# A graph layer and a routed feed-forward layer on one core: the start re-ordered, statistics moved forward, pads and weights spread over the transfer queue

## The chip, the cores and the metric

The kernel runs on one core of one Trainium2 chip. The metric is the device time of the whole program in microseconds (us). Three runs of the kernel before gave 534.66, 533.95 and 534.15 us, median 534.15 us.

## The reference

The input `x` is 32 graphs of 256 nodes with 128 features, so 8192 rows. One adjacency matrix (256 x 256) serves all graphs.

```python
h = matmul(x, W);  s1 = h @ a1;  s2 = h @ a2            # x = layernorm(input)
e = leaky_relu(s1[:, :, None] + s2[:, None, :], 0.2)
attention = softmax(where(adj > 0, e, NEG_BIG), axis=-1)
x = input + elu(matmul(attention, h))
logits = layernorm(x) @ Wr + br                          # 64 experts
top2, index = top_k(logits, 2);  gates = softmax(top2)
out = x + sum over the two experts of gate * (relu(xn @ W1[e] + b1[e]) @ W2[e] + b2[e])
```

## The kernel before, in words

The program has three stages. **Stage 1** goes through the 32 graphs in a software pipeline. One graph g is at a different point on each engine. PE (TensorE) transposes x, projects it with the centred weights, makes the scores, transposes the probabilities, attends and makes the router's logits. ACT (ScalarE) copies and takes exponentials. DVE (VectorE) finds row extremes (`top_score`), takes statistics with `bn_stats` and `bn_aggr`, adds the residual, finds the two best experts, and works out the place of each row (`own_ranks`, `places`, `place_words`). POOL (GpSimd) then issues four indirect transfers for each graph (line 409), which scatter the normalised rows by expert into DRAM: graphs 0 to 15 into `early_rows`, graphs 16 to 31 into `late_rows`. A step n on DVE holds `top_score(n)`, the residual of graph n-2, the top experts of graph n-4 and the places of graph n-5. The order in a step is written out by hand in the loop over n at the end of each engine's block.

The first layer norm needs mean and variance of each x tile ahead of its graph. For graphs 0 to 5 they come from `head_stats` and `head_mom`, for graph n+4 from `x_stats` (line 618) in step n, n from 2 to 27, and two `bn_aggr` in `moments` (line 661). What DVE does before step 0: constants, centring the weights (588), `head_stats(0)`, the mask, three bf16 parts of the router's bias (603 to 609), a copy of `b1` (611). PE's first projection (942) waits for all of it.

**The hand-over** ends stage 1. DVE turns the counts into a plan of 192 tiles of 128 rows (lines 795 to 854). **Stage 2** runs these tiles: SP loads a tile's rows, PE transposes it and multiplies it with that expert's weights, DVE adds `b2` (905), and POOL scatters the result (417). **Stage 3** reads the results back, weighs them and writes the output.

SP issues nearly all large transfers, in this order: x in three pieces (306), `pads_a` and `pads_b` (310), which write 4224 KB each of neutral rows ahead of each expert's region, then eight parts of W1 (315) and W2 (318), each released by a count of attended graphs (`o_done`). After graph 15 is scattered it issues 64 copies (328), which move the unfilled rest of each expert's early tile to its late region. Then come `b2` in two pieces (334), and the tiles' rows (358 or 361). `b2` goes over the memory that stage 1 used (`b2b`), so its pieces wait until that is free. DVE waits for W1 and PE for W2 ahead of stage 2, and DVE waits for `b2` ahead of its first line 905.

## Time and profile before

| | |
|---|---|
| median of three runs | 534.15 us |
| profiled execution | 534.54 us |
| its span, first to last instruction | 532.1 us |
| PE busy | 397.9 us (75%) |
| DVE busy | 410.9 us (77%) |
| ACT busy | 270.4 us (51%) |
| POOL busy | 320.7 us (60%) |
| chain that ended last | DVE 39%, issue 21%, DMA 14%, PE 8% |

The profiled execution lies 2.4 us over its span. In the profile POOL is busy only while it issues an indirect transfer, and "issue" is time in which an engine waited for nothing that the profile shows. The shares are means over stages with different limits, so each stage is read by itself.

### The profile page before, as it was taken

To read this page: it belongs to the slowest core of one execution; us is meant where nothing else is said; L and a number is where in the kernel's file an instruction comes from. 1 tells how busy PE (TensorE), PEld (TensorE's weight loads), DVE (VectorE), ACT (ScalarE), POOL (GpSimd) and SP (SyncE) were. 2 spreads that over 40 slices of the span, in tenths; PEclk is the share of its full clock that TensorE was granted. 3 is DMA by queue.
4 is the path that set the end of the run, shared out by engine and by line. 5 is a ranking of instruction groups with operands and counts; after the bars stand their busy time and mean duration, and the time that the engine had idled before them with its cause. 6 is when DMAs were issued, how large, how long until landed. Compare 5 with 4: busy or idle time off the path is not lost.

```text
span 532.1 us, 14138 instructions
## 1 busy us (share of the span) xinstructions
PE 397.9 (75%) x3154; PEld 357.1 (67%) x3155; DVE 410.9 (77%) x2177; ACT 270.4 (51%) x838; POOL 320.7 (60%) x343
## 2 busy tenths in 40 slices
PE   2799989888988975277988888888988889892000
PEld 1688877777877853077878878887878788781000
DVE  4379999999899986666777768777767677681897
ACT  1498878787778860033545444444535455450000
POOL 1006777776677777426777777777677777775000
PEclk9999999999899975578999999999989999996555
DMA  8999999981344546623333333333333332221997
GB/s 240 269 237 244 276 339 335 343 268 48 90 113 111 123 112 218 209 63 85 98 91 99 99 93 87 99 98 88 91 85 98 84 92 66 51 47 33 353 348 214
DMA packets 102709, 81.64 MB, mean 153 GB/s; under 512 B 11337, under 2 KB 95514, under 8 KB 102418
## 3 DMA queue, kind: packets, MB, share of 16 engines
q1 hardware_dynamic: 91248, 63.72, 46.6%
q0 software_dynamic: 10240, 17.09, 9.9%
q10 hardware_dynamic: 1186, 0.43, 0.4%
q8 instruction: 14, 0.23, 0.2%
q14 instruction: 21, 0.17, 0.1%
HBM read 51.28 MB, written 38.40 MB: 169 GB/s over the span
## 4 chain that ended last, share of the span: by engine, by line
DVE 39%; issue 21%; DMA 14%; PE 8%; DVEq 7%; POOL 7%; ACT 2%; POOLq 1%; ACTq 1%; SPq 0%
DMA expert_results<-tok,dest 10%; DVEq L253 5%; POOL expert_results L417 4%; DVE b2b L624 3%; DVE x_all L917 3%; DVE x_all L922 3%; POOL late_rows L409 3%; DVE stats L650 2%; DVE b2b L705 2%; DVE b2b L637 2%; PE bank L1079 2%; DVE b2b L723 2%; DVE wide L870 2%; DVE tok L905 2%; DVE stats_x L618 2%
## 5 line engine op out<-in xcount | busy, mean ns | idle before, releaser
L417 POOL DMA_INDIRECT expert_results<-tok,dest x192 | 189.6, 987 | 78.5 <-issue 58.5
L1079 PE MATMUL bank<-wide 128*128 128x128 f32 x768 | 126.0, 288 | 28.9 <-DVE wide L870 28.9
L1079 PEld LDWEIGHTS bank<-wide 128*128 128x128 f32 x768 | 103.6, 196 | 36.2 <-DVE wide L870 35.0
L1097 PE MATMUL bank<-w,wide 128*128 x768 | 122.3, 283 | 5.5 <-issue 5.1
L1097 PEld LDWEIGHTS bank<-w,wide 128*128 128x128 f32 x768 | 102.7, 195 | 11.0 <-issue 11.0
L547 ACT ACTIVATE wide<-bank,rden 128x128 f32<-128x128 f32 x192 | 59.9, 363 | 87.0 <-PE bank L1079 81.1
L409 POOL DMA_INDIRECT early_rows<-tok,dest x64 | 65.5, 1024 | 62.4 <-DVE dest L734 47.8
L547 ACT ACTIVATE wide<-bank,negmax 128x128 f32<-128x128 f32 x192 | 60.0, 363 | 60.4 <-PE bank L1079 60.4
L409 POOL DMA_INDIRECT late_rows<-tok,dest x64 | 63.5, 993 | 25.7 <-issue 14.9
L905 DVE TENSOR_TENSOR tok<-bank,b2b 128x128 f32<-128x128 f32 x192 | 55.3, 288 | 29.9 <-DMA expert_results<-tok,dest 27.4
L862 DVE COPY wide<-bank 128x128 f32<-128x128 f32 x192 | 54.7, 285 | 13.2 <-PE bank L1072 6.5
L870 DVE COPY wide<-w1b 128x256 f32 x192 | 64.4, 335 | 0.3 <-issue 0.3
L865 DVE SCALAR_TENSOR_TENSOR dest<-tok,cole 128x1 uint32<-128x1 f32 x192 | 40.5, 211 | 30.8 <-issue 30.8
L1072 PE MATMUL bank<-ident,tok 128*128 128x128 f32 x192 | 54.6, 284 | 4.4 <-DMA tok<-early_rows 3.9
L969 PE MATMUL bank<-b2b 128*128 128x130 f32 x256 | 37.6, 293 | 1.3 <-ACT b2b L482 1.3
L951 PEld LDWEIGHTS bank<-ident,b2b 128*128 128x128 f32 x256 | 36.2, 204 | 1.5
L951 PE MATMUL bank<-ident,b2b 128*128 128x128 f32 x256 | 36.2, 288 | 0.0
L969 PEld LDWEIGHTS bank<-b2b 128*128 128x128 f32 x256 | 32.9, 201 | 2.1 <-ACT b2b L482 2.1
L1072 PEld LDWEIGHTS bank<-ident,tok 128*128 128x128 f32 x192 | 27.9, 145 | 8.1 <-issue 4.6
L488 ACT ACTIVATE b2b<-bank,rden 128x128 f32<-128x128 f32 x64 | 20.1, 366 | 24.8 <-DVE rden L632 24.6
L624 DVE CUSTOM_DVE_ANT_0 b2b<-bank,b2b 128x256 f32<-128x256 f32 x64 | 24.4, 418 | 6.8 <-ACT b2b L468 6.5
L475 ACT ACTIVATE b2b<-b2b,negmax 128x256 f32<-128x256 f32 x64 | 29.3, 520 | 0.2 <-DVE negmax L624 0.2
(165 smaller groups left out, 692.9 us busy)
## 6 DMA issues: line engine op xcount, KB each, us to landing
tok<-late_rows SPq DMA_DIRECT2D x130, 66.0 KB
w1b<-L_ffn_W SPq DMA_DIRECT2D x8, 1024.0 KB
w<-L_ffn_W SPq DMA_DIRECT2D x16, 512.0 KB
w1b<-expert_results SPq DMA_DIRECT2D x8, 1024.0 KB, 11.9
early_rows<-b2b SPq DMA_DIRECT2D x1, 4224.0 KB, 35.9
late_rows<-b2b SPq DMA_DIRECT2D x1, 4224.0 KB, 44.2
late_rows<-early_rows SPq DMA_DIRECT2D x64, 66.0 KB
out<-x_all SPq DMA_DIRECT2D x8, 512.0 KB, 5.9
```

The lines of the kernel that those rows point to most:

```text
L409: pool.indirect_dma_start(out=xs_a if g < MID else xs_b, out_offset=bass.IndirectOffsetOnAxis(ap=dest[q][:, TOPK * i + k:TOPK * i + k + 1] ...
L417: pool.indirect_dma_start(out=ys, out_offset=bass.IndirectOffsetOnAxis(ap=ydest[k], axis=0), in_=yout[k % NB], in_offset=None, bounds_chec ...
L547: ins = nc.scalar.activation(hT[q][:, c, :], f_h[q][:, c, :], ACT.Relu, bias=bias[k % NB][:, c:c + 1])
L862: nc.vector.tensor_copy(xT[k % 2], f_xT[k % 2])
L865: nc.vector.scalar_tensor_tensor(out=ydest[k % UN], in0=xin[k % NB][:, D + 1:D + 2], scalar=cole[:, bass.ds(e, 1)], in1=xin[k % NB][:, D:D ...
L870: nc.vector.tensor_copy(wbuf[k % 2], w1b[:, bass.ds(e, 1), 0:HID]).then_inc(fed[k % NB], 1)
L905: nc.vector.tensor_tensor(yout[k % NB], f_y[k % NB], b2b[:, bass.ds(e[k] * D, D)], ALU.add).then_inc(y_done[k % NB], 1)
L951: ins = mm(ps_z[:, i, j * P:(j + 1) * P], h[g % NH][:, j, 3 + D:4 + D].to_broadcast([P, P]), ident[:, :], **more)
L969: ins = mm(ps_o[:, i, :], pT[g % 2][:, j, i * P:(i + 1) * P], h[g % NH][:, j, 0:HE], start=(j == 0), stop=(j == GT - 1))
L1072: nc.tensor.transpose(f_xT[k % 2], xin[k % NB][:, 0:D], ident[:, :]).then_inc(x_turned[k % NB], 1)
L1079: ins = mm(f_h[q][:, c, :], wbuf[q][:, c * P:(c + 1) * P], xT[q], start=True, stop=True)
L1097: ins = mm(f_y[k % NB], hT[k % 2][:, c, :], w2[:, bass.ds(e[k], 1), c, :], start=(c == 0), stop=(c == HC - 1))
```

## The change

The change has five parts.

1. **Start.** SP loads the first two pieces of x (12 tiles), then `a`, the router's weights, bias and `b1`. It waits for the adjacency matrix, which ACT issues right behind W. Only then does it load the other 16 and 36 tiles of x. The weights are centred by one product with `centre` (identity minus 1/128) for W and one for its transpose, in place of product, subtraction and transpose. The router's bias and `b1` are prepared in step 1, and the first projection waits for W, `a` and x alone.
2. **Dummy products.** PE does 6, 2, 3 and 6 extra bf16 products of 256 columns between its first tasks (`keep_warm`).
3. **Statistics of x.** `X_EARLY = (2, 2, 3, 3, 2)`: steps 0 to 4 take those of two, two, three, three and two graphs (6 to 17), each later step those of one, so that the last is in step 18. `mom` has a place for each graph. The statistics of graphs 2 to 5 go ahead of step 0.
4. **Pads.** `pads_a` is issued when all of x has landed, `pads_b` when 16 graphs are attended.
5. **Weights.** Six of the eight parts of W1 and W2 are released at other counts of attended graphs, and the last two parts are issued behind the 64 copies, ahead of `b2`.

SP's queue from the copies on, before (`w1b`, `w` are W1 and W2 in on-chip memory, `b2b` is the memory that receives `b2`, `tok<-` is a tile of rows for stage 2):

```order
L325 UNCONDITIONAL_BRANCH [waits scattered1,scattered2,scattered0,scattered3,pads_out,left_done]
...
L328 DMA late_rows<-early_rows 16x1056
L325 REGISTER_ALU
L325 COMPARE_AND_BRANCH
L334 DMA b2b<-L_ffn_b 128x3610 [waits o_done]
L334 DMA b2b<-L_ffn_b 128x4582 [waits dest_done,counted,gate_sub,x1_done,lg_done]
L253 TENSOR_LOAD tile_r [waits scattered3,table,scattered2,copied,scattered1,scattered0]
```

The same place of SP in the changed kernel:

```order
L350 UNCONDITIONAL_BRANCH [waits scattered1,scattered2,scattered0,scattered3,pads_out,left_done]
...
L353 DMA late_rows<-early_rows 16x1056
L350 REGISTER_ALU
L350 COMPARE_AND_BRANCH
L314 DMA w1b<-L_ffn_W 128x8x256
L319 DMA w<-L_ffn_W 128x8x128 x2
L314 DMA w1b<-L_ffn_W 128x8x256
L319 DMA w<-L_ffn_W 128x8x128 x2
L363 DMA b2b<-L_ffn_b 128x3610 [waits o_done]
L363 DMA b2b<-L_ffn_b 128x4582 [waits dest_done,counted,gate_sub,x1_done,lg_done]
L256 TENSOR_LOAD tile_r [waits scattered3,table,scattered2,copied,scattered1,scattered0]
```

Six transfers of weights now stand between the copies and `b2`, and so ahead of the loads of the first tiles.

DVE in step 2, before, from the probabilities' `minus_elu` of graph 0 (637) to the statistics of its residual (650); the ISA rows are `top_score(2)`:

```order
L637 SCALAR_TENSOR_TENSOR b2b<-bank,rden,b2b 128x128 [waits um_done]
L637 SCALAR_TENSOR_TENSOR b2b<-bank,rden,b2b 128x128
L624 ISA b2b,negmax<-bank,b2b 128x256 [waits relu_done]
...
L618 BN_STATS stats_x<-x_all 128x6 [waits x_in2]
L618 BN_STATS stats_x<-x_all 128x6
L644 TENSOR_TENSOR x_all<-x_all,b2b 128x256 [waits elu_done]
L632 RECIPROCAL rden<-bank 128x4 [waits o_done]
L650 BN_STATS stats<-x_all 128x6 [waits x1_done]
```

The same step of DVE in the changed kernel (the reciprocal is now line 672):

```order
L648 BN_STATS b2b<-x_all 128x6 [waits x_in2]
L648 BN_STATS b2b<-x_all 128x6
L684 TENSOR_TENSOR x_all<-x_all,b2b 128x256 [waits elu_done]
L654 BN_AGGR mom<-b2b 128x2 [waits xstats_done]
L654 BN_AGGR mom<-b2b 128x2
L648 BN_STATS b2b<-x_all 128x6 [waits x_in2]
L648 BN_STATS b2b<-x_all 128x6
L654 BN_AGGR mom<-b2b 128x2 [waits xstats_done]
L654 BN_AGGR mom<-b2b 128x2
...
L672 RECIPROCAL rden<-bank 128x4 [waits o_done]
L690 BN_STATS stats<-x_all 128x6 [waits x1_done]
```

Three graphs' statistics (one such group of four rows is left out) stand ahead of the reciprocal, on which ACT's next exponential and then its next `above` wait.

```diff
-FILLS = 7 + 2 * NH
+FILLS = 6 + 2 * NH
-X_TILES = (0, 4, 12, NT)
+W1_AT, W2_AT, PADS_B_AT = (1, 3, 6, 8, 11, 13), (2, 5, 7, 10, 12, 15), MID
+X_TILES = (0, 4, 12, 28, NT)
+X_EARLY = (2, 2, 3, 3, 2)
+WARM = (6, 2, 3, 6)
...
         def _(sp):
-            for q, (first, last) in enumerate(zip(X_TILES, X_TILES[1:])):
-                sp.dma_start(x_all[:, first:last, :], x_v[:, first:last, :]).then_inc(x_in[q], 16)
-            sp.wait_ge(fill_done, FILLS)
-            for pads in (pads_a, pads_b):
-                sp.dma_start(pads, pad[:, None, :].to_broadcast([P, NE, ROW])).then_inc(pads_out, 16)
-            for q in range(W_PARTS):
-                sp.wait_ge(o_done, 2 * q + 1)
...
-                sp.wait_ge(o_done, 2 * q + 2)
...
+            load_x(0)
+            load_x(1)
+                sp.dma_start(a_sb[:, :], a.rearrange("(t f) o -> f (t o)", t=2)).then_inc(a_in, 16)
+            sp.dma_start(wr_sb, Wr).then_inc(route_in, 16)
+            sp.dma_start(br_sb, br.rearrange("(o e) -> o e", o=1)).then_inc(route_in, 16)
+            sp.dma_start(b1_sb, b1).then_inc(b1_in, 16)
+            sp.wait_ge(adj_in, 16 * GT)
+            load_x(2)
+            load_x(3)
+            sp.wait_ge(fill_done, FILLS)
+            sp.wait_ge(x_in[-1], 16)
+            load_pads(pads_a)
+            for q in range(len(W1_AT)):
+                sp.wait_ge(o_done, W1_AT[q])
+                load_w1(q)
+                sp.wait_ge(o_done, W2_AT[q])
+                load_w2(q)
+            sp.wait_ge(o_done, PADS_B_AT)
+            load_pads(pads_b)
             sp.wait_ge(left_done, 1)
             sp.wait_ge(pads_out, 32)
...
+            for q in range(len(W1_AT), W_PARTS):
+                load_w1(q)
+                load_w2(q)
             b2_flat = b2.rearrange("e d -> (e d)")
...
         def _(dve):
-            dve.wait_ge(wm_ps, 1)
-            nc.vector.tensor_tensor(w_sb[:, 0:D], w_sb[:, 0:D], ps_wm, ALU.subtract).then_inc(wc_done, 1)
             head_stats(0)
-            dve.wait_ge(wT_ps, 1)
+            dve.wait_ge(w_ps, 1)
             nc.vector.tensor_copy(wT, ps_wT).then_inc(wT_sb, 1)
+            nc.vector.tensor_copy(w_sb[:, 0:D], ps_wm).then_inc(w_done, 1)
...
+            head_stats(1)
+            head_mom(1)
...
+            def x_of_step(n):
+                first = AHEAD_1 + (sum(X_EARLY[:n]) + max(n - len(X_EARLY), 0))
+                return [g for g in range(first, first + (X_EARLY[n] if n < len(X_EARLY) else 1)) if g < NG]
...
                 if n == 0:
-                    head_stats(1)
-                    head_mom(1)
-                if n >= 2 and live(n + 4):
-                    x_stats(n + 4)
+                    head_rstd(1)
+                if n == 1:
+                    route_bias()
+                if x_of_step(n):
+                    x_moments(x_of_step(n)[0])
                 if live(n - 2):
                     residual(n - 2)
+                if x_of_step(n):
+                    x_sums(x_of_step(n)[0])
+                for g in x_of_step(n)[1:]:
+                    x_moments(g)
+                    x_sums(g)
...
         def _(pe):
+            def keep_warm(products):
+                for _ in range(products):
+                    mm(bank[4][:, 0:2 * P], before[:, :], ident[:, :].bitcast(BF16), start=True, stop=True)
+            pe.wait_ge(consts, 3)
+            keep_warm(WARM[0])
+            pe.wait_ge(w_in, 16)
+            mm(ps_wT, w_sb[:, 0:D], centre, start=True, stop=True)
+            mm(ps_wm, centre, w_sb[:, 0:D], start=True, stop=True).then_inc(w_ps, 1)
             turn_x(0)
+            keep_warm(WARM[1])
+            pe.wait_ge(wT_sb, 1)
+            pe.wait_ge(a_in, 16)
             mm(ps_wa, wT, a_sb[:, :], start=True, stop=True).then_inc(wa_ps, 1)
+            keep_warm(WARM[2])
+            pe.wait_ge(w_done, 1)
             pe.wait_ge(wa_done, 2)
...
+                if n == 2:
+                    pe.wait_ge(consts, 7)
+                    pe.wait_ge(fill_done, FILLS)
+                    keep_warm(WARM[3])
+                    pe.wait_ge(mask_done, 1)
```

## Rows read from the trace of the kernel before

**Rows 1.** Chain of waits, the start: start us, us, what

```profile
4.41 8.28 DMA b2b<-L_ffn_br
```

**Rows 2.** Timeline, start of stage 1: start, length, engine, line, operation, count, idle before

```profile
10.89 0.43 DVE L598 TENSOR_SCALAR tok<-tok 128x512 f32<-128x512 int32 x1 [1.56 <-DMA tok<-adj]
16.80 0.61 PE L948 MATMUL bank<-b2b,identb 128*128 128x512 bf16 x1 [0.99 <-ACT b2b L460]
17.20 1.91 PE L951 MATMUL bank<-ident,b2b 128*128 128x128 f32 x8
20.15 0.42 DVE L624 CUSTOM_DVE_ANT_0 b2b<-bank,b2b 128x256 f32<-128x256 f32 x1 [6.23 <-ACT b2b L468]
24.63 0.42 DVE L624 CUSTOM_DVE_ANT_0 b2b<-bank,b2b 128x256 f32<-128x256 f32 x1 [0.28 <-ACT b2b L468]
27.33 1.05 PE L951 MATMUL bank<-ident,b2b 128*128 128x128 f32 x8
42.29 0.17 DVE L734 CAST dest<-destf 128x4 uint32<-128x4 f32 x1
```

**Rows 3.** Windows of VectorE: stretch, its length, busy (instructions), PEclk, DMA share, GB/s

```profile
20.15:42.36 22.21, 16.74 (x97) 1.00 1.24 243
174.00:179.04 5.04, 5.00 (x29) 1.00 0.48 122
```

**Rows 4.** Timeline of GpSimd, stage 1: scatters of rows, same columns

```profile
42.75 1.12 POOL L409 DMA_INDIRECT early_rows<-tok,dest  x1 [40.11 <-DVE dest L734]
129.59 0.96 POOL L409 DMA_INDIRECT early_rows<-tok,dest  x1 [0.30 <-issue]
167.70 0.96 POOL L409 DMA_INDIRECT late_rows<-tok,dest  x1 [0.53 <-DVE dest L734]
173.24 0.96 POOL L409 DMA_INDIRECT late_rows<-tok,dest  x1 [0.53 <-DVE dest L734]
188.53 0.96 POOL L409 DMA_INDIRECT late_rows<-tok,dest  x1 [0.31 <-DVE dest L734]
218.79 0.95 POOL L409 DMA_INDIRECT late_rows<-tok,dest  x1 [0.30 <-issue]
```

**Rows 5.** Timeline of SyncE's transfers: start, time in issuing, line, count

```profile
15.82 16.66 SPq L310 DMA_DIRECT2D late_rows<-b2b  x1
134.48 67.86 SPq L328 DMA_DIRECT2D late_rows<-early_rows  x64
202.56 13.59 SPq L334 DMA_DIRECT2D b2b<-L_ffn_b  x2
226.36 0.36 SPq L358 DMA_DIRECT2D tok<-early_rows  x1
```

**Rows 6.** DMA issues of the page: queue, count, KB (1024 bytes) each, us from issue to landing

```profile
w1b<-L_ffn_W SPq DMA_DIRECT2D x8, 1024.0 KB
w<-L_ffn_W SPq DMA_DIRECT2D x16, 512.0 KB
early_rows<-b2b SPq DMA_DIRECT2D x1, 4224.0 KB, 35.9
late_rows<-b2b SPq DMA_DIRECT2D x1, 4224.0 KB, 44.2
b2b<-L_ffn_b SPq DMA_DIRECT2D x1, 2291.0 KB, 9.3
b2b<-L_ffn_b SPq DMA_DIRECT2D x1, 1805.0 KB, 8.5
```

**Rows 7.** Windows: PE, PEld, DVE, ACT, POOL busy, PEclk, DMA share, GB/s

```profile
116.00:120.00 4.00, 3.38 (x34) 2.84 (x32) 3.97 (x26) 3.05 (x9) 2.87 (x3) 1.00 0.27 89
120.00:124.00 4.00, 3.38 (x33) 3.15 (x33) 4.00 (x24) 3.10 (x12) 3.12 (x3) 1.00 0.18 55
206.00:208.00 2.00, 0.39 (x5) 0.39 (x6) 2.00 (x13) 0.00 (x0) 1.70 (x2) 0.50 0.96 385
```

**Rows 8.** Timeline, first tile of stage 2, same columns as rows 2

```profile
228.30 0.45 PE L1072 MATMUL bank<-ident,tok 128*128 128x128 f32 x1 [3.92 <-DMA tok<-early_rows]
```

More of the change, by code:

```diff
@@ L101, in build @@
         onesb = early(P, dt=BF16)
-        mean_w = early(P)
+        centre = early(P)
         ones1 = early(P, parts=1)
@@ L111, in build @@
         stats_h = early(HT, 6)
+        stats_x = [early(GT, 6) for _ in range(2)]
         mom_h = early(HT, 2)
@@ L129, in build @@
         eps = sb("eps", [P, 1])
-        stats_x = [sb(f"stats_x{i}", [P, GT, 6]) for i in range(2)]
         stats_1 = [sb(f"stats_1{i}", [P, GT, 6]) for i in range(2)]
-        mom = [sb(f"mom{i}", [P, 2, GT, 2]) for i in range(2)]
+        mom = sb("mom", [P, NG, 2, GT, 2])
         logv = [sb(f"logv{i}", [P, 2, GT]) for i in range(2)]
@@ L187, in build @@
         ps_wm = bank[6][:, 128:256]
[L188 to L189 removed]
+        ps_wT = bank[3][:, 0:P]
+        ps_wa = bank[2][:, 0:2]
         ps_b1 = bank[7][:, 0:HC * NE]
@@ L319, in _, with load_pads @@
                       .then_inc(w2_in, 16)
+            def load_pads(pads):
+                sp.dma_start(pads, pad[:, None, :].to_broadcast([P, NE, ROW])).then_inc(pads_out, 16)
+            load_x(0)
+            load_x(1)
+            with nc.allow_non_contiguous_dma(reason="256 words of a vector, laid on the partitions"):
+                sp.dma_start(a_sb[:, :], a.rearrange("(t f) o -> f (t o)", t=2)).then_inc(a_in, 16)
[15 more added lines that the diff above has]
+            load_pads(pads_b)
             sp.wait_ge(left_done, 1)
@@ L429, in _ @@
             act.dma_start(w_sb[:, 0:D], W).then_inc(w_in, 16)
-            with nc.allow_non_contiguous_dma(reason="256 words of a vector, laid on the partitions"):
-                act.dma_start(a_sb[:, :], a.rearrange("(t f) o -> f (t o)", t=2)).then_inc(w_in, 16)
             for i in range(GT):
@@ L619, in x_stats, with x_sums @@
                 ins.then_inc(xstats_done, 1)
+            def x_sums(g):
+                dve.wait_ge(xstats_done, g - AHEAD_1 + 1)
+                for i in range(GT):
+                    ins = nc.vector.bn_aggr(mom[:, g - AHEAD_1, 1, i, :], stats_x[g % 2][:, i, :])
+                ins.then_inc(xmom_done, 1)
+            def x_of_step(n):
+                first = AHEAD_1 + (sum(X_EARLY[:n]) + max(n - len(X_EARLY), 0))
+                return [g for g in range(first, first + (X_EARLY[n] if n < len(X_EARLY) else 1)) if g < NG]
             def top_score(g):
@@ L654, in moments @@
                 dve.wait_ge(x1stats_done, g + 1)
-                wait_past(dve, log_done, g - 1)
                 for i in range(GT):
-                    ins = nc.vector.bn_aggr(mom[g % 2][:, 0, i, :], stats_1[g % 2][:, i, :])
-                if live(g + AHEAD_1):
-                    dve.wait_ge(xstats_done, g + 1)
-                    for i in range(GT):
-                        ins = nc.vector.bn_aggr(mom[g % 2][:, 1, i, :], stats_x[(g + AHEAD_1) % 2][:, i, :])
+                    ins = nc.vector.bn_aggr(mom[:, g, 0, i, :], stats_1[g % 2][:, i, :])
                 ins.then_inc(mom_done, 1)
@@ new lines, in _, with route_setup @@
+            pe.wait_ge(w_done, 1)
+            pe.wait_ge(wa_done, 2)
+            def route_setup():
+                pe.wait_ge(b1_in, 16)
+                for c in range(HC):
+                    ins = nc.tensor.transpose(ps_b1[:, c * NE:(c + 1) * NE], b1_sb[:, c * P:(c + 1) * P],
+                                              ident[0:NE, 0:NE])
+                ins.then_inc(b1_ps, 1)
+                pe.wait_ge(iota_done, 6)
+                mm(ps_rank, ones1, starts_a[:, None, :].to_broadcast([1, GT, NE]), start=True, stop=True)
```

97 lines of the change are left out of this document (43 added, 54 removed).

## The prediction

> **What bounds the kernel now.** I read the page for the shape, then the chain of waits, the timelines of the start and of the hand-over, and last SP's transfers, since the change re-orders these. The reader is to see four limits, one after the other.
>
> The start is a wait for small loads: in the chain the router's bias takes 8.28 us to land [rows 1], and the first scores are multiplied only at 16.80, so that DVE's first `top_score` is at 20.15 [rows 2]. From then to the first finished places at 42.29 DVE is busy 16.74 of 22.2 us [rows 2, 3]: there are some 5.5 us of pauses, and no more, in which statistics can hide. After that DVE is the bound: one graph takes 5.54 us with x statistics (POOL at 167.70 and 173.24) and 5.04 without, DVE busy for 5.00 of them [rows 3, 4]. POOL follows DVE closely: from 173.24 to 188.53 it needs 15.29 us for three graphs, 5.10 each, of which the waits for DVE are 0.3 [rows 4]. So stage 1 can't go much under 5.05 us a graph by either engine. Its last scatter is issued at 218.79 and SP loads the first tile at 226.36, which PE turns at 228.30 [rows 4, 5, 8]. What follows is paced by stage 2 itself and I carry it over unchanged.
>
> **The change part by part.** *Start.* Bias and `b1` no longer stand before the first projection. What the first scores then wait for is the mask. The adjacency matrix holds it until 10.89 today, with 3.3 MB of x in flight beside it [rows 2]. With only 12 tiles of x (0.8 MB) and W ahead I put its landing near 7.5, as an estimate; two passes of 0.43 us and three small operations between them end at about 9.3, and the scores come behind six dummy products at about 10.4. From scores to `top_score` is 3.35 us today (16.80 to 20.15) [rows 2]; a little less if the clock is up. So step 0 is at 13.4 and not 20.15. Bounds: 12.5, and 15.5 if the adjacency lands as late as now.
>
> *Statistics.* From step 0 to the first places DVE does 16.74 us of work. Statistics of graphs 2 to 5 leave it (moved ahead, -2.3), the bias preparation enters (+1.2), both from their lengths in the start. Nine more graphs' statistics enter. One graph costs 5.54 - 5.04 = 0.50 us where other work stands between `bn_stats` and `bn_aggr` [rows 3, 4]. Eight or nine of these stand back to back, where the second waits for the end of the first; I take 0.65, so 5.9 us. The sum is 21.5 us. Not all of it fits the pauses: in steps 1 to 4 the reciprocal is queued behind the statistics, ACT's exponential waits for the reciprocal, and ACT's next `above` and so DVE's next `top_score` wait for that. I keep 4.9 us of pause, so 26.4 us and first places at 39.8: 2.5 us earlier. Bounds: 35 to 36 with almost no pause, 42.3 if the longer steps eat the whole early start. Later the nine steps 19 to 27 are without x statistics: 9 x (5.54 - 5.05) = 4.4 us. Stage 1's compute and scatters therefore end 6.9 us earlier, bounds 4.4 to 10.5.
>
> By the Trainium skill, "TensorE: Matmul & The Clock Gate", Part 1, the array starts at 1.2 GHz and comes to 2.4 GHz after sustained work. The trace agrees: the eight score products take 1.91 us early and 1.05 later [rows 2]. By that rule the dummy products would save 0.9 us in the first scores; my sum has half of it.
>
> *Pads.* `pads_b` is issued at the 16th attended graph, some 28 us before the copies can start. In the queue today the second pads landed 44.2 us after 15.82, so at 60.0, the first at some 39: 21 us each [rows 5, 6]. It lands about 5 us ahead of need. I cost it at nothing; the cover is these 5 us.
>
> *Weights.* Here is the new wait. The 64 copies are issued by SP at its own pace, 67.86 us from 134.48 to 202.34 [rows 5], whatever the queue does. They start when graph 15 is scattered (its last issue is at 129.59 [rows 4]), and of the nine shorter steps only one lies before that. So they move by 2.5 + 0.5 = 3.0 us alone, not by 6.9, and end at 199.3. Behind them now stand a quarter of W1 and W2, 2 x 1024 + 4 x 512 KB = 4.19 MB, then `b2`, 1805 + 2291 KB = 4.19 MB, and only then the first tiles' loads. Today the first `b2` lands at 202.56 + 8.5 = 211.1, the second is issued near 215.8 and lands at about 225.1, just before the first tile is asked for at 226.36 [rows 5, 6]. The rate of the weights: 16.8 MB go from 60.0 to about 116.4 (the window 116 to 120 has a DMA share of 0.27, that of scatters alone is 0.18) [rows 7], so 297 GB/s, and 4.19 MB take 14.1 us. For `b2` I take the two landings less the start and end of a transfer: 6.2 and 8.3 us. The sum: 199.3, 1.8 until data moves, 14.1, 14.5, and 0.8 for the first tile behind it, gives 230.5 where PE's first turn is at 228.30 today [rows 8], rounded with the load's own landing: 2.3 us later. The queue's ends: 26.5 us (weights at 340 GB/s, `b2` at 385 - 55 = 330 GB/s [rows 7], hardly any start) to 34.1 us (both `b2` at their whole 8.5 and 9.3), against 31.2 taken.
>
> The Trainium skill, "DMA: Bandwidth & Descriptors", section "Queues, rings and completion order", says that on each DMA engine the descriptors of a queue are consumed in ring order, while completion is not in order. The two pads, landing one after the other, agree with the first half. By the second half a tile could land before the last of `b2`, by what one engine lags behind another; no run here shows how much.
>
> *The sum.* 534.54 + 2.3 = 536.8 for a profiled execution. The one of before lies 0.39 us above the median of its runs, so 536.5. The gains of 6.9 us at POOL and DVE turn into a wait at SP's queue.
>
> **The rivals.** *The queue doesn't hold the hand-over* (the other side). If the tiles' loads come past the backlog, the first turn goes with the scatters, 6.9 us earlier. Then `b2` is what is late: DVE needs it some 6.5 us after the first turn, so at 227.9, and it lands near 230. The gain is 4.5 to 5 us: 529.7; without that wait, 527.3. For it: SP stands idle at 202 to 215 today, so the queue has slack, and rates over 330 GB/s are seen [rows 7]. Against it: 8.4 MB must go through after 199.3, which needs 25 us at 330 GB/s, so until 224 at least, where the scatters would allow 219.5.
>
> *Gain and wait cancel.* The same mechanism, but the first places come 5 us earlier, or the queue needs 29 us: the first tile is then within 1 us of today, 534.2. For it speaks that 5.5 us of pauses are there [rows 3]; against it the reciprocal's place.
>
> *`pads_b` holds the copies.* The wait for both pads stands before the copies. If weights released at counts 11 to 15 are still in the queue, `pads_b` lands after 131; from that point on each microsecond costs one at the end. With 3 us: 539.5. Against it: 12.6 MB of weights at 297 GB/s are 42 us, and there are over 55 for them.
>
> **How the numbers follow.** Two changes of under 0.2% (1.07 us) can't be told from none; faster is below 533.1, slower above 535.2. The forecast has 0.60 (own range 535 to 539; 0.08 of it within the bound). Cancelling has 0.20 (0.08 of it faster, 0.12 same). The queue not holding has 0.12, pads 0.08. So faster 0.20, same 0.20, slower 0.60. The range 532.5 to 540 leaves out most of the first rival and the far end of the last.
>
> **What would show it.** In the profile after: `top_score` first at 13 to 14; first scatter near 40.2; POOL's pace 5.05 from graph 14 on, its last scatter near 212. DVE's plan done near 218. SP: copies start near 131.5 and end near 199.3, six weight transfers right behind; the second `b2` lands near 230; PE's first turn of a tile at 230 to 231, ended by the DMA of the tile, which has been issued some 10 us before. It is wrong if the tile lands within 2 us of its issue, or if `b2` has landed by 225. Wrong in the start if DVE's first places are before 38 or after 42.

## The result: 0.5% faster, where slower was forecast

| | before | after |
|---|---|---|
| median | 534.36 us (20 runs, 530.06 to 535.59) | 531.03 us (20 runs, 528.26 to 534.16) |
| ratio, 95% interval | | 0.9949, 0.9929 to 0.9968 |
| profiled execution | 534.54 us | 528.26 us |
| its span | 532.1 us | 526.1 us |
| DVE, PE busy | 410.9, 397.9 us | 410.8, 392.9 us |

The forecast was 536.5 us in a range from 532.5 to 540, and the time is below it. The profiled execution of after is the fastest of its 20 and lies 2.8 us under their median, that of before 0.4 us over the first three's. So the two profiles are 6.3 us apart where the medians are 3.3. The steps below are read from the profiles, the worth of a change from the medians; where the steps of an execution at after's median lie, no profile shows.

The start of stage 1 in the profile after, VectorE's (DVE's) timeline: start, length, engine, line, operation, count, idle time before and what ended it. The last row of the fence is a window: stretch, length, busy time and count, PEclk, DMA share, GB/s.

```profile
13.24 0.42 DVE L664 CUSTOM_DVE_ANT_0 b2b<-bank,b2b 128x256 f32<-128x256 f32 x1 [2.04 <-ACT b2b L491]
38.14 0.17 DVE L769 CAST dest<-destf 128x4 uint32<-128x4 f32 x1
13.24:38.22 24.98, 20.78 (x123) 1.00 1.02 236
```

`top_score` comes at 13.24 instead of 20.15, the first places at 38.14 instead of 42.29 [rows 2]. Of the 6.9 us gained at the head 4.15 are left at the first places, because DVE now has 20.78 us of work between them, not 16.74, and its pauses there shrink only from 5.5 to 4.2 us [rows 3].

GpSimd's (POOL's) scatters, same columns as the timeline:

```profile
38.60 1.12 POOL L437 DMA_INDIRECT early_rows<-tok,dest  x1 [36.12 <-DVE dest L769]
126.71 0.96 POOL L437 DMA_INDIRECT late_rows<-tok,dest  x1 [1.73 <-DVE dest L769]
131.88 0.95 POOL L437 DMA_INDIRECT late_rows<-tok,dest  x1 [0.30 <-DVE dest L769]
136.94 0.95 POOL L437 DMA_INDIRECT late_rows<-tok,dest  x1 [0.30 <-DVE dest L769]
207.82 0.96 POOL L437 DMA_INDIRECT late_rows<-tok,dest  x1 [0.31 <-issue]
```

The last scatter is issued at 207.82, 10.97 us earlier than before [rows 4]. Then SyncE's transfers and TensorE's first tile of stage 2:

```profile
100.37 0.38 SPq L323 DMA_DIRECT2D late_rows<-b2b  x1
129.76 65.77 SPq L353 DMA_DIRECT2D late_rows<-early_rows  x64
195.76 0.41 SPq L314 DMA_DIRECT2D w1b<-L_ffn_W  x1
196.62 2.50 SPq L319 DMA_DIRECT2D w<-L_ffn_W  x2
206.46 3.64 SPq L363 DMA_DIRECT2D b2b<-L_ffn_b  x2
215.13 0.35 SPq L387 DMA_DIRECT2D tok<-early_rows  x1
223.65 0.66 PE L1125 MATMUL bank<-ident,tok 128*128 128x128 f32 x2 [10.23 <-DMA tok<-early_rows]
231.30 0.99 POOL L445 DMA_INDIRECT expert_results<-tok,dest  x1 [22.52 <-DVE tok L944]
```

Here is the forecast wait: the tile is issued at 215.13 and turned at 223.65, 8.5 us later; before it was 1.9 us (226.36 to 228.30, [rows 5, 8]). But the turn is 4.65 us earlier than before, where 2.3 later was forecast. What the queue carried, from the page (KB, us from issue to landing) and from windows (columns as in [rows 7]):

```profile
early_rows<-b2b SPq DMA_DIRECT2D x1, 4224.0 KB, 22.6
late_rows<-b2b SPq DMA_DIRECT2D x1, 4224.0 KB, 26.3
b2b<-L_ffn_b SPq DMA_DIRECT2D x1, 2291.0 KB, 13.6
b2b<-L_ffn_b SPq DMA_DIRECT2D x1, 1805.0 KB, 11.3
199.00:201.00 2.00, 0.95 (x4) 0.76 (x4) 0.95 (x7) 0.00 (x0) 1.70 (x2) 0.50 0.99 297
203.00:205.00 2.00, 0.93 (x6) 0.47 (x6) 1.19 (x6) 0.26 (x1) 1.69 (x2) 0.50 1.16 336
207.00:209.00 2.00, 0.27 (x2) 0.18 (x2) 1.32 (x9) 0.00 (x0) 1.48 (x2) 0.50 1.10 362
217.00:219.00 2.00, 0.00 (x0) 0.00 (x0) 0.00 (x0) 0.00 (x0) 0.00 (x0) 0.50 1.03 440
```

`b2`'s second piece is issued at 206.46 + 3.64 - 0.34 = 209.8 and lands 13.6 us later, at 223.35; the tile behind it is turned 0.3 us after that. From 215 to 221 no engine is busy at all: the core waits for this queue alone.

### The profile page after: what moved, and what is told of

Its sections match the earlier page's. It is cut to its first block, busy times and chain, and to the rows that moved or that the text cites. A ratio compares the mean times of both kernels' runs of the same rounds, so it can differ in the third digit from the quotient of the medians.

```text
span 526.1 us, 14171 instructions
## 1 busy us (share of the span) xinstructions
PE 392.9 (75%) x3172; PEld 351.4 (67%) x3173; DVE 410.8 (78%) x2178; ACT 270.5 (51%) x838; POOL 318.5 (61%) x342
## 4 chain that ended last, share of the span: by engine, by line
DVE 46%; issue 19%; DMA 15%; DVEq 7%; PE 6%; POOL 4%; ACT 1%; POOLq 1%; SPq 0%; ACTq 0%
DMA expert_results<-tok,dest 11%; DVEq L256 5%; DVE b2b L664 4%; POOL expert_results L445 4%; DVE x_all L956 3%; DVE x_all L961 3%; DVE tok L726 3%; DVE b2b L740 3%; DVE stats L690 3%; DVE b2b L677 2%; DVE tok L944 2%; DVE x_all L684 2%; DVE b2b L758 2%; DVE wide L909 2%; DVE b2b L648 2%
## 5 line engine op out<-in xcount | busy, mean ns | idle before, releaser
L1132 PEld LDWEIGHTS bank<-wide 128*128 128x128 f32 x768 | 102.1, 193 | 39.0 <-DVE wide L909 36.6
L1150 PE MATMUL bank<-w,wide 128*128 x768 | 120.9, 280 | 4.6 <-issue 4.2
L1150 PEld LDWEIGHTS bank<-w,wide 128*128 128x128 f32 x768 | 101.6, 193 | 10.1 <-issue 10.1
L573 ACT ACTIVATE wide<-bank,negmax 128x128 f32<-128x128 f32 x192 | 59.9, 363 | 65.8 <-PE bank L1132 65.8
L437 POOL DMA_INDIRECT late_rows<-tok,dest x64 | 61.9, 967 | 21.9 <-issue 14.9
L990 PEld LDWEIGHTS bank<-ident,b2b 128*128 128x128 f32 x256 | 33.8, 192 | 1.4
L990 PE MATMUL bank<-ident,b2b 128*128 128x128 f32 x256 | 33.9, 275 | 0.0
L491 ACT ACTIVATE b2b<-bank,b2b 128x256 f32<-128x256 f32 x64 | 26.3, 460 | 2.4 <-PE bank L990 2.4
## 6 DMA issues: line engine op xcount, KB each, us to landing
late_rows<-b2b SPq DMA_DIRECT2D x1, 4224.0 KB, 26.3
```

Of the source, the lines that this page charges most:

```text
L437: pool.indirect_dma_start(out=xs_a if g < MID else xs_b, out_offset=bass.IndirectOffsetOnAxis(ap=dest[q][:, TOPK * i + k:TOPK * i + k + 1] ...
L573: ins = nc.scalar.activation(hT[q][:, c, :], f_h[q][:, c, :], ACT.Relu, bias=bias[k % NB][:, c:c + 1])
L990: ins = mm(ps_z[:, i, j * P:(j + 1) * P], h[g % NH][:, j, 3 + D:4 + D].to_broadcast([P, P]), ident[:, :], **more)
L1132: ins = mm(f_h[q][:, c, :], wbuf[q][:, c * P:(c + 1) * P], xT[q], start=True, stop=True)
L1150: ins = mm(f_y[k % NB], hT[k % 2][:, c, :], w2[:, bass.ds(e[k], 1), c, :], start=(c == 0), stop=(c == HC - 1))
```

## The experiments

Twelve runs, eleven of them of edited kernels, were made in three batches; each batch had runs of the kernel before beside it (medians 534.25, 534.04 and 533.73 us), and the ratios are to those. A ratio isn't always that of the two medians: before's times fall into two groups (see the last experiment), and its median lies in the upper one. "The places" are those of the first graph, unless another is named.

**Theory T**, from the two profiles: the tile waits for the bytes that SP issued ahead of it, so weights behind the copies cost several us; the early x statistics take more from the start than they give back. **Rivals**: the wait is hidden by something that would last as long; or the early statistics are what shortens stage 1.

**All weights ahead of the second pads** (`weights_ahead`, from after):

```diff
-W1_AT, W2_AT, PADS_B_AT = (1, 3, 6, 8, 11, 13), (2, 5, 7, 10, 12, 15), MID
+W1_AT, W2_AT, PADS_B_AT = (1, 2, 3, 5, 6, 8, 9, 11), (2, 3, 4, 6, 7, 9, 10, 12), 13
```

> The changed kernel with all eight parts of W1 and W2 ahead of the second pads; nothing large but b2 stands behind the 64 copies. Theory (SyncE's queue holds the hand-over: in the changed kernel the first tile is asked for at 215.1 and turned at 223.7): the first turn comes within 2 to 3 us of its issue, so near 217, 5 to 6 us earlier than in the changed kernel; median 525 to 527, 1.0 to 1.2% under the changed kernel. Rival (b2's own two pieces or VectorE's plan bound it as well): under 2 us of gain. A second risk: the queue is full until about 124, and if the second pads land after 129 the copies start later and the gain shrinks one for one.

Measured: 522.44 us (6 runs, 521.39 to 523.89), ratio 0.9781, 0.9751 to 0.9811.

```profile
128.88 69.60 SPq L353 DMA_DIRECT2D late_rows<-early_rows  x64
198.70 6.03 SPq L363 DMA_DIRECT2D b2b<-L_ffn_b  x2
216.17 0.35 SPq L387 DMA_DIRECT2D tok<-early_rows  x1
218.14 0.45 PE L1125 MATMUL bank<-ident,tok 128*128 128x128 f32 x1 [4.73 <-DMA tok<-early_rows]
```

Issue to turn is 1.97 us again, and the turn 5.5 us earlier than in after, with the last scatter where it was (207.81), both as expected. The median gains 6.6 to 8.6 us on after's two medians (531.03, 529.08), more than the turn gains, and lies 2.6 us under the expected range; where the rest comes from isn't shown. The wait behind the copies is real: 8.5 us in after, of which some 2.0 are the load itself, and the edit takes the rest away, less 1.0 us by which the tile is now issued later.

**The same edit on the kernel before** (`late_weights_alone`: its last two parts of W1 and W2 moved behind the copies):

```diff
-            for q in range(W_PARTS):
+            for q in range(W_PARTS - 2):
...
+            for q in range(W_PARTS - 2, W_PARTS):
+                e = slice(q * NE // W_PARTS, (q + 1) * NE // W_PARTS)
+                sp.dma_start(w1b[:, e, 0:HID], W1[e].rearrange("e d n -> d e n")).then_inc(w1_in, 16)
```

(and W2's transfers with it.)

> The kernel before with one edit: the last two of eight parts of the weights go behind the 64 copies. Theory (the queue needs 28 us from the last copy to the first tile; copies end at 202.3): first turn at 230.4 in place of 228.3, so 1.5 to 3 us slower than before, about 536.5. Rival (a load can overtake, or the queue has slack): no change, within 0.5 us.

Measured: 536.19 us (12 runs), ratio 1.0047, 1.0023 to 1.0071.

```profile
135.26 66.32 SPq L328 DMA_DIRECT2D late_rows<-early_rows  x64
211.88 5.40 SPq L341 DMA_DIRECT2D b2b<-L_ffn_b  x2
225.44 0.36 SPq L365 DMA_DIRECT2D tok<-early_rows  x1
231.25 0.66 PE L1079 MATMUL bank<-ident,tok 128*128 128x128 f32 x2 [7.67 <-DMA tok<-early_rows]
```

The moved weights alone make the kernel before slower by 0.2 to 0.7%, as expected: the turn is 5.8 us after the issue and 2.95 us later than [rows 8]. From the copies' end (201.58) to the turn it is 29.7 us, where the forecast's queue had 31.2 and after's has 28.1.

**The early statistics taken out** (`old_x_stats`, from after):

```diff
-X_EARLY = (2, 2, 3, 3, 2)
+X_EARLY = (0, 0, 1, 1, 1)
```

> The changed kernel with x statistics in the steps of the kernel before (graph n+4 in step n from 2 on). Theory (the queue bounds the hand-over, only what moves the start of the copies counts): first places some 2 us earlier than in the changed kernel (less work ahead of them), one long step more ahead of the copies (+0.5): the copies start 1 to 2 us earlier, the last scatter comes 2 to 3 us later, and the time is 1 to 1.5 us below the changed kernel. Rival (the shorter steps 19 to 27 are what pays): 2 to 4 us slower than the changed kernel.

Measured: 524.14 us (6 runs), ratio 0.9816, 0.9786 to 0.9845: 5 to 7 us *better* than with them. From `top_score` at 12.97 to the places DVE's window and rows read:

```profile
12.97:33.73 20.76, 15.46 (x87) 1.00 0.98 245
33.65 0.17 DVE L769 CAST dest<-destf 128x4 uint32<-128x4 f32 x1
```

Against after the busy time is 5.32 us less (15.46 and 20.78), the pauses 1.1 us more (5.30 and 4.20): the statistics went next to the pauses, not into them. The places come 4.5 us earlier, at 33.65. With them in the early steps the nine late steps save 0.41 us each (5.46 and 5.05 from one graph's places to the next), but for the long one at the middle of stage 1 (6.74 and 6.69). So 3.2 us come back of 4.5 up to the places of graph 23 (160.50 here, 161.77 in after). The last scatter is 2.2 us earlier without them, but 0.8 of that is in the steps from graph 27 to 29, whose length differs from profile to profile (see the last experiment). The copies, which come ahead of most of the late steps, start 5.0 us earlier (124.77), take 1.5 us longer, and the turn is 3.4 us earlier (220.25).

**Both, in steps** (`weights_ahead_x21`): all weights ahead and `X_EARLY = (2, 1, 1, 1, 1)`.

> All weights ahead of the second pads, and x statistics taken early for two graphs in step 0 and for one in every later step (18 fewer instructions ahead of the first places). Theory (with the queue clear, stage 1's last scatter bounds the hand-over, and early statistics cost more in steps 1 to 4 than they fill): first places at 34 to 35.5 against 38.2, last scatter at 204.5 to 206 against 207.8, median 520 to 521.5, 1 to 2 us under weights_ahead (522.4). Rival (taking them early is what makes stage 1 short): last scatter over 208, median over 523.

Measured: 520.64 us (7 runs), ratio 0.9773, 0.9722 to 0.9824; places 34.57, last scatter 207.14, turn 217.72, against 218.14 in `weights_ahead`. Median and places are as expected; the last scatter is 1.1 us behind the expected range, and the turn gains only 0.4 us. With six graphs early the places are 0.9 us later than with three (33.65 in `old_x_stats`); the other six of the twelve cost 3.7 us more (38.23 in `weights_ahead`). The price is not in the first few.

**No dummy products** (`no_dummies`: `WARM = (0, 0, 0, 0)` in after, which leaves out TensorE products whose results nobody reads).

> The changed kernel without its 17 dummy products. Theory: the start is then at 1.2 GHz until the first scores at least; first places 0.5 to 2 us later than the 38.1 of the changed kernel, time 0.5 to 2 us more. Rival (VectorE's work hides the slow clock): within 0.5 us.

Measured: 533.35 us (12 runs), ratio 1.0002, 0.9973 to 1.0031. TensorE's first scores of after, then of this kernel:

```profile
11.08 1.25 PE L990 MATMUL bank<-ident,b2b 128*128 128x128 f32 x8
```

```profile
11.09 1.92 PE L990 MATMUL bank<-ident,b2b 128*128 128x128 f32 x8
```

They start at the same time and take 0.67 us more here; `top_score` is at 13.91, and the places are at 41.03 instead of 38.14. So 0.67 us at the head become 2.9 at the places. In the windows of both TensorE goes on at different speed (after, then this kernel):

```profile
14.00:18.00 4.00, 2.68 (x21) 2.42 (x22) 2.61 (x19) 3.37 (x10) 0.00 (x0) 1.00 1.05 291
```

```profile
14.00:18.00 4.00, 3.00 (x13) 2.46 (x13) 2.37 (x15) 1.98 (x7) 0.00 (x0) 1.00 1.04 288
```

21 products in 2.68 us beside 13 in 3.00, both under a granted clock of 1.00. The second graph's eight score products take 1.05 us in after (at 15.09) and 1.92 here (at 17.11). The turn is at 229.65, 6.0 us later than in after. The forecast put some half a microsecond on the dummies, and the expectation at most 2 us; the median is 2.3 us over 531.03 and 4.3 over 529.08. Without the dummies the changed kernel isn't faster than the kernel before, as far as these runs can tell.

**After, once more** (`after_again`, unchanged, in the second batch):

> The changed kernel once more, for a second profile: its first profiled execution (528.3) was the fastest of 20, whose median is 531.0. Theory (SyncE's queue holds the hand-over): whatever varies, the first turn of a tile follows the end of the 64 copies by 27 to 29 us, and a slower execution shows a later end of the copies, whose length was 65.8 to 69.6 us in the profiles so far. Rival: the difference lies in stage 2, after the first scatter of a result.

Measured: 529.08 us (10 runs), ratio 0.9943, 0.9903 to 0.9983: the result holds. Its copies start at 128.36 and are 67.66 us long, after's at 129.76 and 65.77, so they end within 0.5 us of each other, and the turn is at 223.54 and 223.65, here 27.5 us behind that end, as expected. The profiled execution took 527.57 us, again less than the median, so what is longer in a slower execution stays open.

**The start alone** (`start_alone`): after without early statistics, both pads right behind x, all eight parts of the weights spread over the attended graphs 1 to 16, none behind the copies.

```diff
-W1_AT, W2_AT, PADS_B_AT = (1, 3, 6, 8, 11, 13), (2, 5, 7, 10, 12, 15), MID
+W1_AT, W2_AT, PADS_B_AT = (1, 3, 5, 7, 9, 11, 13, 15), (2, 4, 6, 8, 10, 12, 14, 16), MID
-X_EARLY = (2, 2, 3, 3, 2)
+X_EARLY = (0, 0, 1, 1, 1)
...
-            sp.wait_ge(x_in[-1], 16)
             load_pads(pads_a)
+            load_pads(pads_b)
...
-            sp.wait_ge(o_done, PADS_B_AT)
-            load_pads(pads_b)
```

> The start of the changed kernel alone (ordered transfers, weights centred in one product, dummy products, bias in step 1); x statistics, both pads and all weights in the order and at the counts of the kernel before. Theory: first places at 33.7 to 34.5 as in old_x_stats, last scatter near 206, no weights behind the copies, so the first turn near 216: median 520.5 to 522.5. Rival (spreading pads and weights is worth something by itself, the pads' 8.4 MB beside the first steps slow them): first places after 36, over 525.

Measured: 519.68 us (6 runs, 518.46 to 520.80), ratio 0.9764, 0.9713 to 0.9815, 0.8 us under the expected range. Places 33.30, last scatter 205.85, and

```profile
124.46 68.93 SPq L351 DMA_DIRECT2D late_rows<-early_rows  x64
213.16 0.35 SPq L385 DMA_DIRECT2D tok<-early_rows  x1
215.13 0.45 PE L1123 MATMUL bank<-ident,tok 128*128 128x128 f32 x1 [3.67 <-DMA tok<-early_rows]
```

This keeps the new order at the start, the centred product and the dummies, with the weights spread but not late. It beats before by 2.4% by the ratio (14.4 us, or 2.7%, by the medians) and after by 9.4 to 11.3 us: the late weights and pads and the early statistics took back 65 to 78% of what the rest had brought.

**The first four tiles from ScalarE's queue** (`tiles_by_act`, from after), so that they don't stand behind SP's transfers in one queue:

```diff
+                    if first and k < NB:
+                        continue
...
+            row = words_of(mybir.EngineType.Activation, tile_r[0:1, 0:NB], NE * (REG_A + REG_B) - P)
+            for k in range(NB):
...
+                    act.dma_start(xin[k], xs_a[bass.ds(within(r, 0, NE * REG_A - P), P), :]).then_inc(xin_in[k], 16)
```

> The changed kernel with the loads of the first four tiles issued by ScalarE, on its own queue; all else of the queue of SyncE stays as it is. Theory (a load on SyncE's queue stands behind 8.4 MB): the tiles land 2 us after their issue, first turn at 217 to 218 in place of 223.7; then b2, which lands at 223.4, is what VectorE waits for before its first line 944; first scatter of a result at 226 to 228 in place of 231.3, so 3 to 5 us less. Rival (all queues share the engines and the bandwidth is what is short): first turn after 221, less than 1.5 us gained.

Measured: 529.25 us (10 runs), ratio 0.9931, 0.9894 to 0.9968, the same as after. The theory falls, the rival of the expectation holds.

```profile
208.25 3.38 SPq L363 DMA_DIRECT2D b2b<-L_ffn_b  x2
215.42 0.36 ACTq L587 DMA_DIRECT2D tok<-early_rows  x1
225.28 0.66 PE L1140 MATMUL bank<-ident,tok 128*128 128x128 f32 x2 [12.07 <-DMA tok<-early_rows]
b2b<-L_ffn_b SPq DMA_DIRECT2D x1, 2291.0 KB, 13.7
```

Another queue doesn't help: 66 KB issued at 215.42 are there at 225.3, again 0.3 us after `b2`'s second piece (211.3 + 13.7). The trace's records of single DMA packets show why. The tiles' packets, of 528 bytes, begin only at 218.85, when those of `b2`'s first piece are over (why not earlier, the trace doesn't say). Until 223.0 they go one for one with packets of `b2`'s second piece, which have 18328 bytes: 9 to 13 of the tiles' and 8 to 13 of `b2`'s in each half microsecond. A tile and the piece have 128 packets each, so at one for one the first tile is through when the piece is. It gets half of the turns and 3% of the bytes. Behind `b2`, 149 and 115 of the tiles' packets go in half a microsecond. What holds the tile is not its place in SP's queue but the large packets of the transfer under way.

**The tiles ahead of `b2`'s second piece** (`tiles_before_b2`, from after):

```diff
-            load_b2(b2_mid, NE * D)
...
+                    if first and k == NB:
+                        load_b2(b2_mid, NE * D)
```

> The changed kernel with the second piece of b2 issued behind the first four tile loads instead of ahead of them. Theory A (the first tile waits for all bytes issued ahead of it, b2's second piece last): its turn comes about 4 to 6 us earlier, at 217.5 to 219.5 (223.5 in the changed kernel), the second piece lands at 225 to 227, the first product with b2 waits for it, and of the gain 2 to 4 us reach the end: median 526 to 528. Theory B (the engines share their time between all transfers under way): the turn stays at 221 or later, the second piece lands about 224 as before, median 529. Theory C (the piece's late landing costs stage 2 as much as the earlier tile gives): turn earlier, end unchanged within 0.7 us.

Measured: 526.51 us (4 runs), ratio 0.9883, 0.9826 to 0.9939.

```profile
215.17 0.37 SPq L388 DMA_DIRECT2D tok<-early_rows  x1
217.98 0.34 SPq L363 DMA_DIRECT2D b2b<-L_ffn_b  x1
218.25 0.77 PE L1126 MATMUL bank<-ident,tok 128*128 128x128 f32 x2 [4.81 <-DMA tok<-early_rows]
226.66 0.29 DVE L902 COPY wide<-bank 128x128 f32<-128x128 f32 x1 [4.06 <-DMA b2b<-L_ffn_b]
```

Theory A to the number: the turn at 218.25, the piece in by 226.66, DVE waiting 4.06 us for it, and POOL's first scatter of results at 230.11, 1.2 us earlier than in after. The tile in its turn comes 0.3 us behind `b2`'s first piece, which lands at 206.88 + 11.1 = 218.0. The median gains 2.6 to 4.5 us on after's, as expected, though the profile shows only the 1.2. The forecast's first rival had said what would happen if a tile came past the backlog, and this is it: `b2` is then what is late.

**Early statistics on an empty queue** (`start_and_x`: `start_alone` with `X_EARLY = (2, 2, 3, 3, 2)`) and **only in the first pause** (`start_x20`: with `(2, 0, 1, 1, 1)`):

> The kernel start_alone with the statistics of 12 graphs put back ahead of the first top-8 chain, as the changed kernel has them; all loads stay where start_alone has them, none behind the token copies. Theory (the early statistics delay the first places and give back less): first places about 38.0 us (33.3 in start_alone), first scatter 38.5, the nine steps without statistics 0.41 us shorter each, last scatter 207.5 to 208 (205.85 in start_alone), copies start 128.5, first tile turn about 217.5, median 522, ratio to the kernel before 0.977. Rival (the statistics only looked dear because of the loads beside them): first places within 1 us of start_alone's and the last scatter at 202 to 204, median 517 or less.

> start_alone with the statistics of two graphs taken in the first step's pause while the mask arrives and none in the next, so that two late steps lose their statistics. Theory (only work in a real pause of VectorE is free): first places 33.3 to 34, two late steps 0.41 us shorter, last scatter about 205.2, but the end is set by the copies and the weights behind them, which start with the middle scatter: median 519 to 520, no difference from start_alone that can be told. Rival (any early statistics displace the top-8 chain): first places 35 or later, last scatter 206.5 or later, median 521.

Measured, in one batch: 521.94 us (6 runs, 521.51 to 523.85), ratio 0.9817, 0.9774 to 0.9860, and 519.91 us (6 runs, 515.75 to 523.18), ratio 0.9761, 0.9708 to 0.9814. Their first and last scatters, first of `start_and_x`, then of `start_x20`:

```profile
37.14 1.12 POOL L435 DMA_INDIRECT early_rows<-tok,dest  x1 [34.66 <-DVE dest L767]
206.81 0.95 POOL L435 DMA_INDIRECT late_rows<-tok,dest  x1 [0.30 <-issue]
```

```profile
34.18 1.12 POOL L435 DMA_INDIRECT early_rows<-tok,dest  x1 [31.70 <-DVE dest L767]
204.84 0.95 POOL L435 DMA_INDIRECT late_rows<-tok,dest  x1 [0.30 <-issue]
```

With nothing late in the queue the nine more graphs' early statistics still cost: 3.4 us at the first scatter (33.77 in `start_alone`), 2.9 at the start of the copies (127.34 and 124.46), 0.9 at the turn (216.02 and 215.13), and the median is 2.3 us higher. By the places of graph 23 nearly all is back (160.31 and 160.14); most of the 0.96 us at the last scatter is again in the steps from graph 27 to 29. The rival (a last scatter by 204) falls; the theory had the first scatter 1.4 us too late. Two graphs in the one long pause cost 0.4 us at first and bring 0.4 by the places of graph 23 (159.74). The last scatter is 1.0 us earlier than in `start_alone`, and the median, with runs over 7 us, can't show it.

**Dummies at the middle of stage 1, in before** (`before_mid_dummies`). Before's profile has a long step there that no other profile has:

```diff
+                    for _ in range(6):
+                        mm(bank[7][:, 2 * P:4 * P], before[:, :], ident[:, :].bitcast(BF16), start=True, stop=True)
```

> The kernel before with six dummy products of 256 columns ahead of TensorE's wait in the middle of stage 1, which keep TensorE busy there; nothing else is changed. Theory (part of the kernel before's executions lose 3 to 5 us because the granted clock falls to 0.50 in that wait, as at 131 to 138 us of its profile): granted clock 1.00 at 132 to 134 us, the two steps around the middle scatter together 11.7 us instead of 14.5, and all runs between 528.5 and 532, median 530.5, ratio to the kernel before 0.993. Rival (the two groups of times have another cause, such as the length of the token copies): times spread over 529 to 535.5 as before, ratio 1.000.

Measured: 530.80 us (12 runs, 529.16 to 533.88), ratio 0.9977, 0.9944 to 1.0009. Windows of before, then of this kernel (columns as [rows 7]):

```profile
132.00:134.00 2.00, 2.00 (x11) 1.47 (x10) 2.00 (x10) 1.79 (x7) 1.29 (x2) 0.50 0.04 15
```

```profile
132.00:134.00 2.00, 2.00 (x19) 1.72 (x17) 1.97 (x13) 1.94 (x8) 0.96 (x1) 1.00 0.01 4
```

The granted clock is 1.00 instead of 0.50 (2.4 instead of 1.2 GHz), and TensorE does 19 products in the 2 us, not 11. The step behind the middle is 5.53 us long (132.94 to 138.47), in before 7.62: 2.1 us. With the step ahead of it, it is 12.4 us and not the expected 11.7. The times don't settle the rest. Before's 17 runs fall into two groups, 8 at 529.3 to 531.3 and 9 at 533.7 to 536.0; with the dummies 7 are at 529.2 to 531.1 and 5 at 532.0 to 533.9. The upper group has come down, but it hasn't gone, and the interval holds 1.

The same two profiles differ in a second place, over 60 us behind the dummies (before, then this kernel):

```profile
194.00:196.00 2.00, 2.00 (x11) 2.00 (x11) 1.24 (x11) 0.20 (x1) 1.50 (x2) 0.50 0.46 112
```

```profile
194.00:196.00 2.00, 0.98 (x11) 0.61 (x12) 1.97 (x11) 1.43 (x5) 1.39 (x3) 1.00 0.27 68
```

In every profile the granted clock falls to 0.50 once near the end of stage 1 and stays there until stage 2; the moment differs. In this kernel it is after 196 us and in before after 192, and from the places of graph 27 to those of graph 29 it takes 9.0 us here and 11.2 in before, where DVE waits for TensorE. `start_x20`, with the fall after 184, also has 9.0; the twelve other profiles have 10.4 to 11.7. That is another 2.2 us that one execution has and another hasn't, and the dummies don't aim at it. So the middle's fall may be part of the two groups of times, and so may this one; how much of them either makes isn't shown.

## Why the prediction was wrong, step by step

**Start: right in time, in part by luck.** Step 0 was put at 13.4 and is at 13.24. But the first scores didn't wait for the mask, which is done at 9.0. `no_dummies`, with no product ahead of them, has the wait:

```profile
10.71 0.59 PE L987 MATMUL bank<-b2b,identb 128*128 128x512 bf16 x1 [1.14 <-ACT b2b L483]
```

They wait for ScalarE's scaled copy of the projection. They start at 10.70 in after, 0.3 us later than forecast, and `top_score` follows in 2.5 us, not 3.0. First places: 39.8 forecast, 38.14 measured. The sum of DVE's work was 21.5 us and is 20.78 (a graph's statistics were taken at 0.65 us; nine of them cost 5.32 in all, so 0.59), the pauses kept were 4.9 us and are 4.2. Both terms were a little too dear: 1.4 us together, within the bounds given.

**Stage 1's steps: too small, and the term for the shorter steps near the mark by luck.** The last scatter was to move by 6.9 us and moved by 10.97. The places gave 4.15 instead of 2.5, and 2.1 us come from the step behind the middle (5.53 us long instead of 7.62 where the clock stays up), which leaves 4.7, where 4.4 were forecast for nine shorter steps. `old_x_stats` splits them: the nine steps give 3.2 us, 0.41 each instead of 0.49 and nearly nothing at the middle. The other 1.5 had no term: every step with statistics is 5.46 us long, not 5.53 as before, in `old_x_stats` too. The fall of the clock was in the profile of before, and I had not asked whether it would be there again. None of this reached the end, since the queue held it.

**Pads: right.** `pads_b` is issued at 100.37 and lands at 100.37 + 26.3 = 126.7, 3.1 us ahead of the copies at 129.76; 5 us were forecast. That rival is out.

**Queue: right in kind, too long in size, and this decides.** This is the step that failed: what the queue needs from the start of the copies to the first tile. The turn was forecast at 230.6 and is at 223.65, 6.95 us earlier. Three terms make it up:

| term | forecast | after | difference |
|---|---|---|---|
| start of the copies | 131.5 | 129.76 | -1.7 |
| length of the copies | 67.86 | 65.77 | -2.1 |
| from their end to the turn | 31.2 | 28.1 | -3.1 |

The first follows from the places. The second was taken as fixed ("at its own pace"), but over the profiles of these kernels it is 65.8 to 70.8 us long. The three profiles whose copies start at 134 us or later have 66.3 to 67.9, the five with a start before 128 have 67.3 to 70.8; what makes it longer stays open. In `after_again` the first two differences are -3.1 and -0.2: their sum is firmer than either.

The third term has its error in `b2`. The weights' last packet starts at 212.86, 17.3 us behind the copies, where the sum had 1.8 + 14.1 = 15.9; from there to the landing of the second piece (223.35) it is 10.5 us, where it had 6.2 + 8.3 = 14.5. Up to the landing of the first piece the sum had 22.1 us, and it is 217.8 - 195.53 = 22.2. That is luck: the weights were taken 1.4 us too short and the piece as much too long. The second piece was to take another 8.3 us and took 5.55 (217.8 to 223.35), 2.35 MB at 423 GB/s; the tile was to follow 0.8 us behind and followed 0.3. The 8.3 came from a landing of 9.3 us [rows 6] less 1.0 for "the start and end of a transfer". The packet records of before show what these 9.3 are: 1.0 us to the first packet, 7.8 of packets at 300 GB/s, the first 3 of them beside the last scatters, and 0.5 to the landing. In after the piece's packets take 6.9 us, and 1.5 of these lie beside the end of the first piece. In `tiles_before_b2` the same 2.35 MB, issued at 217.98 behind nothing but beside the first tiles, are in by 226.66, 8.7 us: 1.0 to the first packet, 7.3 of packets at 320 GB/s and 0.4 at the end. So a cost read off a landing beside other work was carried to a queue where the pieces follow each other closely with nothing beside them. Over the six profiles with late weights and the tiles behind both pieces it is 27.5 to 30.1 us from the end of the copies to the turn, the second piece 5.5 to 6.4 of them; none has the 31.2 or the 8.3.

By the Trainium skill, "DMA: Bandwidth & Descriptors", section "Anatomy of one DMA — SWDGE (gpsimd) path", a transfer that GpSimd issues has some 2.0 us fixed and bytes at 436 GB/s beside. These are SyncE's; taken over to them as an estimate, it would be 5.4 us for the piece behind others and 7.4 alone, and the trace, with 5.55 and 8.7, agrees for the first and is 1.3 us over for the second, with 1.4 us fixed and the slower rate. It would have taken 2.9 us off the forecast.

**Tile behind the backlog: right.** `weights_ahead`, `late_weights_alone` and `tiles_before_b2` each move the turn as the bytes ahead of it move. The forecast named SP's queue as the reason, and there it was too narrow: from ScalarE's queue the tile waits as long. The Trainium skill, "DMA: Bandwidth & Descriptors", section "Queues, rings and completion order", says that each engine alternates between the queues by whole packets. The trace agrees: from 218.85 to 223.0 the tiles and `b2` take turns one for one, at 528 and 18328 bytes. The same section says that the increment of the semaphore comes only after every earlier write of that engine, across queues. That could add at most the end of a packet under way, and no run here separates it.

**The rest: nearly right.** It was carried over unchanged. From POOL's first scatter of results to the end it is 294.8 us in after and 296.15 in before; the other profiles have 294.2 to 296.8. So 1.35 us of the difference between the two profiles is noise in after's favour.

**The rivals.** The first, with a chance of 0.12, put the time at 529.7 with the tiles passing the backlog. The time came near (531.03), the mechanism didn't: tiles didn't pass. What happened is the second, "gain and wait cancel", in a stronger form: it had 5 us on the places *or* 29 us of queue within 1 us of before; 4.15 us and 28.1 came together, with shorter copies. The range of the queue alone was 26.5 to 34.1 us, so its low end, the early bound of the first places (35 to 36) and 2 us on the copies lay over 10 us under the forecast. The range of 532.5 to 540 gave three independent terms the width of one.

## What to carry to other kernels

A saving ahead of a long serial transfer chain is worth what it does to the *start* of the chain: here scatters came 11 us earlier and the end 3 to 6, until the weights left the place behind the copies, which brought 6.6 to 8.6 us more. When a queue's length is worked out from landings, look at what lay beside each landing and how much of it overlaps the transfer ahead: here 8.3 us taken from a landing beside scatters were 5.55 in a full queue. Pauses can't be added up as room for work: in this chain of several engines, "5.5 us of pauses", most of them near 1 us or under, held 1.1 us of 5.3 us of statistics. One profile of each kernel can mislead by 2 us where the clock falls at another moment.

## What the runs showed of the hardware that I had not expected

- `b2`'s loads (a vector laid on 128 partitions) run at 415 to 448 GB/s once the scatters are over and while no tile is worked on (213 to 221 us of after and `tiles_by_act`), beside 297 to 362 for the weights with scatters beside them. In before, with scatters until 218.79, the second piece showed 276 at 216 to 220 and 356 at 220 to 224; in `tiles_before_b2`, beside the first tiles, 303 and 312 at 219 to 223.
- A 66 KB load on the other hardware queue took 9.9 us beside them: its packets of 528 bytes went one for one with `b2`'s of 18328.
- In the profile of before TensorE had two pauses of 0.62 and 0.69 us (up to 128.84 and 129.87) and was busy 0.69 of the 2 us from 128 to 130; the granted clock then fell to 0.50 from 132 to 138. With six products in the second pause it stayed at 1.00, but so it did in `late_weights_alone`, which has none there: of three profiles with this stage 1, one shows the fall.
- The granted clock reads 1.00 while eight score products take 1.92 us (`no_dummies`, at 11.09 and 17.11), as long as in before at 136.13, where it reads 0.50: at the start of a kernel the column doesn't tell how fast TensorE runs. The dummy products there are worth 2.9 us of the first places.
